# Attention softmax: eight exponentials with bias and accumulated sums on ScalarE, in place of one, with no subtraction and sum on VectorE

### Which function is being tuned?

```python
def _gqa(q, k, v):
    scale = 1.0 / np.sqrt(q.shape[-1])
    scores = jnp.einsum('bsghd,btgd->bghst', q, k) * scale
    p = jax.nn.softmax(scores, axis=-1)
    return jnp.einsum('bghst,btgd->bsghd', p, v)
core = _gqa(q, k, v).reshape(b, s, nh * d)
...
xout = _gqa(qx, kx, vx).reshape(b, s, nh * d)
cat = jnp.concatenate([core, xout], axis=-1)
```

### What does the change do?

The subtraction of the maximum from the scores and the sum over the exponentials leave VectorE. VectorE now only takes the maximum and multiplies it by minus the score scale (8 columns). ScalarE computes the exponentials in eight instructions of 64 columns, straight from the scores' PSUM bank, each with its own maximum as bias and with an accumulated sum. The scores' bank is free for the next unit after the exponentials, not after the subtraction.

```diff
--- before.py
+++ after.py
@@ -1549,7 +1549,7 @@
         q_ready, v_ready = sig("q_ready", 3), sig("v_ready", 1)
         ms_done, rq_done, qn_done = sig("ms2_done", 3), sig("rq_done", 3), sig("qn_done", 3)
         tq_ready, tq_used, v_used = sig("tq_ready", 3), sig("tq_used", 3), sig("v_used", 1)
-        sc_ready, sub_done, exp_done, p_done = sig("sc_ready", 1), sig("sub_done", 1), sig("exp_done", 1), sig("p_done", 1)
+        sc_ready, max_done, exp_done, p_done = sig("sc_ready", 1), sig("max_done", 1), sig("exp_done", 1), sig("p_done", 1)
         rc_done = sig("rc_done", 1)
         pt_ready, pt_used, pv_ready, y_done, cat_done = (sig("pt_ready", 1), sig("pt_used", 1), sig("pv_ready", 1),
                                                          sig("y2_done", 1), sig("cat_done", 1))
@@ -1645,7 +1645,7 @@
 
                 def scores(n):
                     tq_used.wait(pe, n, 3)
-                    sub_done.wait(pe, n.before(), 1)
+                    exp_done.wait(pe, n.before(), 1)
                     q = n.parity
                     for g in range(4):
                         for b in range(2):
@@ -1772,8 +1772,14 @@
                         mean_square(m, 1)
                         mean_square(m, 2)
                     if n is not None:
-                        sub_done.wait(act, n, 1)
-                        act.activation(sc[:, n.parity], sc[:, n.parity], ACT.Exp, scale=QSCALE).then_inc(exp_done.sem, 1)
+                        max_done.wait(act, n, 1)
+                        pt_ready.wait(act, n.before(2), 1)
+                        rc_done.wait(act, n.before(), 1)
+                        for j in range(8):
+                            c = slice(j * T, (j + 1) * T)
+                            i = act.activation(sc[:, n.parity, c], scb[:, c], ACT.Exp, bias=mx[:, j:j + 1], scale=QSCALE,
+                                               accum_out=sm[:, j:j + 1])
+                        i.then_inc(exp_done.sem, 1)
                     if m is not None:
                         affine(m, 0)
                         affine(m, 1)
@@ -1921,13 +1927,10 @@
                     sc_ready.wait(v, n, 1)
                     s3 = scb[:].rearrange("p (g t) -> p g t", t=T)
                     uc(v.tensor_reduce(mx[:], s3, AX.X, ALU.max))
-                    pt_ready.wait(v, n.before(2), 1)
-                    v.tensor_tensor(sc[:, n.parity].rearrange("p (g t) -> p g t", t=T), s3, over(mx[:], 2, [P, 8, T]),
-                                    ALU.subtract).then_inc(sub_done.sem, 1)
+                    v.tensor_scalar(mx[:], mx[:], -QSCALE, None, ALU.mult).then_inc(max_done.sem, 1)
 
                 def inv_sum(n):
                     exp_done.wait(v, n, 1)
-                    uc(v.tensor_reduce(sm[:], sc[:, n.parity].rearrange("p (g t) -> p g t", t=T), AX.X, ALU.add))
                     p_done.wait(v, n.before(), 1)
                     v.reciprocal(rc[:], sm[:]).then_inc(rc_done.sem, 1)
 
```

### What does the profiler show before the change?

How to read it: one execution, slowest core, us unless ns; L and a number is a source line. 1 busy time by engine, 2 the same in 40 slices (tenths; PEclk the granted TensorE clock), 3 DMA queues, 4 the chain that set the end, 5 groups by cost and what they waited for, 6 DMA issues and landing times. The chain is left out here.

```text
span 890.2 us, 19180 instructions
## 1 busy us (share of the span) xinstructions
PE 718.7 (81%) x6948; PEld 481.1 (54%) x6948; DVE 660.2 (74%) x1260; ACT 512.2 (58%) x1538; POOL 365.2 (41%) x435
## 2 busy tenths in 40 slices
PE   3698787879387940687899999999999549999996
PEld 1255464657264630244556565656666426777775
DVE  5989799679597675579998888888888676444443
ACT  4499666637176645577676768677686172222222
POOL 1945363253255443766644554564455013000000
PEclk9999999879587985699999999999999769999999
DMA  5111113111814322012400000000000300000000
GB/s 200 34 41 19 34 19 60 43 22 20 221 38 119 102 66 93 25 49 95 164 1 2 1 0 0 0 0 0 0 1 5 130 1 1 7 7 8 11 7 13
DMA packets 59267, 36.92 MB, mean 41 GB/s; under 512 B 41184, under 2 KB 50240, under 8 KB 59200
## 3 DMA queue, kind: packets, MB, share of 16 engines
q1 hardware_dynamic: 59200, 36.03, 14.4%
HBM read 30.99 MB, written 5.03 MB: 40 GB/s over the span
## 5 line engine op out<-in xcount | busy, mean ns | idle before, releaser
L1824 POOL TENSOR_TENSOR rq<-rq,mhalf 128x4 f32<-128x4 f32 x96 | 99.6, 1037 | 7.5
L1107 POOL TENSOR_TENSOR acc<-acc,far 128x488 f32<-128x488 f32 x54 | 58.1, 1077 | 97.3 <-DVE acc L1246 97.2
L1246 DVE SCALAR_TENSOR_TENSOR acc<-ring,cw,acc 128x504 f32<-128x504 f32 x108 | 79.1, 734 | 17.2 <-ACT far L929 15.8
L667 PE MATMUL ring<-region 128*128 128x512 f16 (+1 forms) x156 | 51.3, 344 | 24.3 <-DVE acc L1246 14.0
L1823 POOL TENSOR_TENSOR rq<-ms,epsw 128x4 f32<-128x4 f32 x96 | 25.2, 263 | 106.2 <-ACT sq L1740 104.2
L928 ACT ACTIVATE acc<-ring,cw 128x512 f32<-128x512 f32 x54 | 36.9, 683 | 52.3 <-PE ring L669 51.4
L2270 POOL TENSOR_TENSOR rs<-mv,eps 128x1 f32<-128x1 f32 x8 | 1.5, 190 | 139.6 <-DVE mv L2359 139.6
L1754 ACT ACTIVATE qT<-pjA,prm 128x512 f32<-128x512 f32 x32 | 24.9, 778 | 51.8 <-PE pjA L1643 51.8
L669 PE MATMUL ring<-region 128*128 128x512 f16 (+1 forms) x156 | 51.5, 344 | 0.0
L668 PE MATMUL ring<-region 128*128 128x512 f16 (+1 forms) x156 | 51.4, 344 | 0.0
L1295 DVE TENSOR_TENSOR Yn<-Yn,Yt 128x31 f32<-128x31 f32 (+15 forms) x93 | 42.4, 456 | 2.1
(11 more groups left out here) (343 smaller groups left out, 2397.9 us busy)
## 6 DMA issues: line engine op xcount, KB each, us to landing
region<-in_w SPq DMA_DIRECT2D x16, 512.0 KB, 4.0
region<-in_wu SPq DMA_DIRECT2D x6, 704.0 KB, 6.5
region<-in_wproj SPq DMA_DIRECT2D x8, 512.0 KB, 5.5
gs<-in_w SPq DMA_DIRECT2D x4, 640.0 KB, 4.9
region<-in_wd SPq DMA_DIRECT2D x4, 512.0 KB, 7.0
ud_dram<-region SPq DMA_DIRECT2D x48, 32.0 KB, 1.7
Ue<-ud_dram SPq DMA_DIRECT2D x3, 512.0 KB, 3.7
yd_dram<-Yn SPq DMA_DIRECT2D x3, 512.0 KB, 2.6
```

Of the source, the lines that this page charges most:

```text
L667: pe.matmul(out, stat_h, mov_h, start=start, stop=False)
L1107: pool.tensor_tensor(a[:, :, 3:], a[:, :, 3:], f[:, :, 0:T - 3], ALU.add).then_inc(summed, 1)
L1246: i = v.scalar_tensor_tensor(dst, src, cw[:, c, 3 - tap:4 - tap], dst, ALU.mult, ALU.add)
L1824: pool.tensor_tensor(rq[:, c], rq[:, c], mhalf[:], ALU.pow).then_inc(rq_done.sem, 1)
```

### How fast was the old version?

| | |
|---|---|
| time, median of 3 | 896.97 us (896.8 to 901.48) |
| profiled execution's own time | 892.08 us |
| its span | 890.2 us |
| mean granted TensorE clock | 0.921 |
| TensorE busy in the span | 718.7 us (81%) |
| VectorE busy | 660.2 us (74%) |
| ScalarE busy | 512.2 us (58%) |
| GpSimd busy | 365.2 us (41%) |
| exponential of the scores, L1776 | 21.1 us, 32 times |
| subtraction of the maximum, L1925 | 22.1 us, 32 times |
| sum, L1930 | 21.6 us, 32 times |

### What was predicted before the run?

It took the attention units' tight handshake as the bound, with VectorE's order behind the exponentials the harder limit: 25 x 1.1 = 27 us, less a little for room elsewhere, 25 us more, so 922 us, range 907 to 938.

### Did it help?

Slower: a run takes 2.6% more time than it did.

| | before | after |
|---|---|---|
| time, median (range) | 896.88 us (893.4 to 901.48) | 920.66 us (916.41 to 928.83) |
| ratio to before | | 1.0258, 95% interval 1.0197 to 1.0318 |
| profiled execution's own time; span | 892.08; 890.2 us | 928.83; 927.0 us |
| mean granted TensorE clock | 0.921 | 0.890 |
| VectorE busy in the span | 660.2 us | 627.1 us |

The changed kernel is 2.6% slower. The profiled execution of the changed kernel is the longest of its four; the first stage, which has the same code in both, took some 7 us more in it, at a granted clock of 0.84 instead of 0.87 in the first 365 us.

A forecast was written before the change was run, and what follows sets the result against it.

The forecast's parts named there:

- the loss per unit: Second stage: each ordinary unit was to take 1.1 us more, in 25 of 32 units, so 27 us.
- The price of the exponentials: ScalarE: eight exponentials of 64 columns at 0.34 us, 2.7 us per unit, some 2.1 us more than before.
- ScalarE's order: ScalarE: with 1.32 us of idle time ahead of it, the next affine step starts about 0.75 us later.
- VectorE's order as the harder limit: VectorE: the reciprocal, and the third scaling behind it, wait for the exponentials; the third scaling starts 1.2 us later.
- P's transposes: TensorE: transposes of P, like third transposes, next projection and next scores, follow the third scaling in order; no size given.
- the unit with the projection: Seven of 32 units, with output projection on TensorE: ScalarE idled 4.81 us there, so the change costs nothing.
- The other side: Exponentials 0.2 us apart fit ScalarE's idle time, third scaling 0.3 us earlier per unit: about 888 us; faster by over 0.5%: 0.06.

### Why was the prediction right, and where it was off?

The prediction was 922 us, the measurement 920.66 us against 896.88 before, so slower by 2.6% (ratio 1.0258, 1.0197 to 1.0318). The direction and the reason (other engines wait for longer exponentials) hold. That the middle of the forecast was met so closely is in part luck: the loss per unit was put too high, and a loss that goes with a lower clock was left out.

**The main cause.** The eight small exponentials take 2.32 us from the first start to the next ScalarE step, where the one of 512 columns took 0.65 us, and two chains wait for their end: VectorE's reciprocal with the third head-norm scaling in order behind it, TensorE's third transposes and the affine step of the keys; and the reciprocal, GpSimd's multiplication of P and TensorE's transposes of P, with the next projection and scores in order behind them. Both deliver the next scores 5.3 to 5.4 us after the start of the exponentials, against 4.45 before (first ordinary unit behind a unit with output projection), and an ordinary unit takes 9.6 to 9.8 us instead of 8.8 to 9.1. Shown by: with one exponential of 512 columns in place of the eight, all else as changed (seven of the eight maxima and sums left out), the kernel took 886.64 us; with the eight kept, but the third scaling ahead of the reciprocal and the transposes of P behind the next projection, so that neither chain holds TensorE, it took 900.49 us, a ratio of 1.0028 (1.0000 to 1.0055) to the kernel before.

**The price of the exponentials: right in kind, a little too high.** It was put at 0.34 us each, 2.7 us per unit, from copies of 128 columns with an accumulator that start 0.40 us apart. They start 0.29 us apart. The Trainium skill, "ScalarE: Activation LUTs", section "Rules for kernel authors", budgets about 0.3 us per instruction with a bias per partition and 0.83 ns per element, which gives an estimate of 0.35 us for 64 columns. The durations in the trace agree (0.33 to 0.38 us); the starts are closer, since a new exponential begins while the accumulator of the one ahead is still being read (551.56, with the read from 551.47 to 551.70). In the same stage of the kernel before, squares of 128 columns with an accumulated sum and one fixed scale for all partitions start 0.25 us apart (528.80, 529.05), closer than the exponentials of 64 columns: the number of columns is not what sets these starts.

**ScalarE's order: the affine step is later, but that alone costs nothing.** The prediction had it 0.75 us later after 1.32 us of idle time, and saw the harder limit elsewhere. In that unit it came 0.36 us later (2.32 us after the start of the exponentials instead of 1.96). With six exponentials of 64 columns added to the kernel before, behind the real one and awaited by nobody, the affine step came later still (2.51 us) and the time was 897.81 us, a ratio of 0.9993 (0.9963 to 1.0024).

**VectorE's order as the harder limit: only half of it.** The prediction named the third scaling behind the reciprocal, 1.2 us later. The trace shows it, 2.69 us after the start of the exponentials instead of 1.82, so 0.87 us later. The Trainium skill, "Perfetto Trace Analysis", section "Tensor Engine Instruction (MATMUL, LD_WEIGHTS)", has ScalarE, VectorE and GpSimd as strict FIFOs; the trace agrees, since the scaling's factors were done 1.2 us before it started. But it is no harder a limit than P. With the scaling put ahead of the reciprocal the tile still took 41.2 us (41.3 without), and TensorE waited 0.97 us for P instead of 1.08 us for the scaling. With the transposes of P moved alone it took the same 9.6 to 9.8 us per unit. The prediction listed P's transposes only among what follows the scaling; they have a wait of their own.

**The loss per unit: 0.78 us, not 1.1.** This is the term that was mis-sized. The means of the ordinary units are 9.74 and 8.95 us. The 1.1 us came from a third scaling 1.2 us later, and that from exponentials of 2.7 us in a single unit, the first behind one with the output projection. With 2.3 us it is 0.87 us later there; in the second and third ordinary unit it started 2.01 and 2.21 us after the exponential already in the kernel before and starts 2.84 us after it now, so 0.83 and 0.63 us later. The three delays average 0.78 us, which is the loss per unit. For 25 units that is 19.5 us, where the prediction had 27, less a little. In the unit with the projection ScalarE still waited 2.95 us, and it took 12.1 us in both kernels: that step held.

**What made the total come out: stretches of a lower clock.** The prediction left it out. In the kernel before, the granted clock in the second stage stays at 1.00 from 440 to 690 us. In the changed kernel it falls in some stretches, from 522 to 524 us to 0.50, the lower of its two levels, and units there are up to 2.5 us longer. The second stage took 23.7 us more from its first scores to its last: 13.7 us are the 18 ordinary ones among its last 24 units at the steady rhythm, 6.6 us what the slow stretches add to it there, and 3.4 us the first seven units, where the clock varies in both kernels. One such stretch, beside a steady one, first of the kernel before, then of the changed one, then of the one with the third scaling ahead of the reciprocal (same columns as in the busy table: stretch, length, busy of each engine, granted clock):

```profile
520.00:560.00 40.00, 37.90 (x369) 25.17 (x368) 33.57 (x62) 28.70 (x126) 21.11 (x33) 1.00 0.00 0
```

```profile
520.00:560.00 40.00, 37.23 (x335) 24.30 (x336) 26.92 (x54) 30.45 (x157) 16.34 (x26) 0.91 0.00 0
600.00:640.00 40.00, 35.57 (x351) 23.72 (x350) 27.70 (x56) 34.13 (x175) 19.77 (x30) 1.00 0.00 0
```

```profile
520.00:560.00 40.00, 36.30 (x356) 23.68 (x354) 28.23 (x56) 33.65 (x174) 18.22 (x29) 1.00 0.00 0
```

At equal clock the changed kernel's TensorE is busy 35.57 of 40 us instead of 37.90. Just ahead of the slow stretch, which sets in near 521 us, it had stood idle for 1.90 us before its third transposes. But such a wait alone does not bring the clock down: with only the transposes of P moved behind the next projection, TensorE stood idle for 1.89 us before its third transposes at 528.75, and the clock stayed at 1.00 there. The kernel with the scaling moved has the same rhythm without such stretches in the later part. Its second stage took 330.2 us, 14.6 us more than before, and the kernel 911.66 us (908.35 to 916.75), where the changed kernel took 920.66 us (916.41 to 928.83) and 922.96 us (918.19 to 923.94) in two comparisons. That this difference is the clock's is read from traces only; no run set the clock apart from the waits.

**The other side.** The case for a faster kernel was small exponentials 0.2 us apart that fit ScalarE's idle time. They were 0.29 us apart. Its sum did not hold either: by the prediction's own working, eight exponentials 0.2 us apart end near 534.1 and let the third scaling start near 534.4, not 0.3 us ahead of the 534.30 of before. The gain on VectorE is real: with a single exponential the third scaling started 1.52 us after its start instead of 1.82, and the lighter VectorE and the direct read brought the time to 886.64 us, 0.9854 (0.9787 to 0.9922) of before.

### What carries over to other kernels?

When one instruction is split into several, look for who waits for its end, not only for the idle time of its own engine: 2.0 us more of ScalarE per unit cost nothing where nobody waited for it, and 1.7 us more cost 34 us where two chains did (886.64 us with one exponential, 920.66 us with eight, the stretches of a lower clock included). Give each chain behind the stretched step its own count, and expect that lifting one of two equal gates moves the wait (1.08 us for one operand became 0.97 us for the other) and leaves the period. An engine that keeps strict order can be freed by putting the work that doesn't depend on the late result ahead of it; here it took a change of order on two engines at once to bring the loss from 2.6% to 0.3%.

### What was not expected of the hardware?

Exponentials of 64 columns straight from PSUM, with bias and accumulated sum, start 0.29 us apart, and from SBUF 0.34 us (those added to the kernel before, 537.70 and 538.04), where the copies of 128 columns with an accumulator start 0.40 us apart. One of 64 columns lasts 0.33 to 0.38 us and one of 512 with the same operands only 0.71 to 0.74 us, so most of the small one is a price per instruction. And a loop with more idle time on TensorE showed stretches of a lower granted clock in a stage where the tighter loops held 1.00; both profiles of the changed kernel and that of the kernel with only the transposes of P moved have them, while the four other kernels (one exponential, scratch exponentials, third scaling moved, both orders changed) hold 1.00 from 450 us to the end of the attention units. The kernel with the third scaling moved has the period of the changed one, so the period alone is not what tells them apart. What does differ is the longest single wait of TensorE in the units from 470 us on: 1.57 to 1.90 us in the kernels with such stretches, and each of the stretches begins behind one of these, against under 1.0 us in the others. But most of the long waits passed at 1.00. What exactly tips the clock stays open.
